# Edge network of a graph kernel: first layer summed in PSUM with edges along the columns, turned one-hots compared on VectorE

### What does this kernel compute?

```python
# 12,500 nodes x 96 features, 200,000 edges sorted by dst, all float32
h = relu(layernorm(x)); x = x + L0(h, src, dst)      # two layers of segment sums and matmuls, x / std
h = relu(layernorm(x)); x = x + L1(h, edge_index)    # mean over incoming edges
h = relu(layernorm(x)); x = x + L2(h, edge_index)    # three graph convolutions
h = relu(layernorm(x)); x = x + L3(h, ...)           # the edge network:

def _L3_gnn_ref(h, Wm1, bm1, Wm2, bm2, Wu1, bu1, Wu2, bu2, drop_mask, src, dst):
    e = jnp.concatenate([h[src], h[dst]], axis=-1)
    e = jax.nn.relu(e @ Wm1 + bm1) @ Wm2 + bm2
    e = e * drop_mask                                  # edge_attr_96, 200,000 x 96
    m = jax.ops.segment_sum(e, dst, num_segments=n)
    z = jnp.concatenate([h, m], axis=-1)
    return jax.nn.relu(z @ Wu1 + bu1) @ Wu2 + bu2
```

### What was edited?

The destinations of a group are now broadcast from DRAM to all 128 partitions (DROW, two buffers), and VectorE compares each with base + partition (PLACE), which gives the turned one-hots (OHT, two buffers) directly, in SBUF. TensorE no longer turns one-hots, and ScalarE no longer copies them. The first layer is summed in PSUM with the edges along the columns: the window times the turned one-hots (512 columns at a time), plus the gathered rows times the identity; VectorE's sum and TensorE's turning of that sum go. The hidden layer of group g+1 is issued ahead of the rest of group g. ScalarE writes the indices for group g+2 when the hidden layer of group g is in PSUM. The setup looks for tiles whose 128 edges all have one destination, and picks the fallback path of the aggregations if there is one. GpSimd's last node phase waits for the end of the edge network, since its buffer is now shared with the messages.

```diff
--- before.py
+++ after.py
...
@@ -141,9 +141,9 @@
         ATTR = [work[:, 2048 + k * TPG * D:2048 + (k + 1) * TPG * D] for k in range(2)]
-        OHT = work[:, 3584:3584 + GE]
-        MSG = work[:, 4608:4608 + TPG * D].rearrange("p (i f) -> p i f", i=TPG)
-        PRE = work[:, 5376:5376 + TPG * D].rearrange("p (i f) -> p i f", i=TPG)
+        OHT = [work[:, 3584 + k * GE:3584 + (k + 1) * GE] for k in range(2)]
+        DROW = [work[:, 8840 + k * GE:8840 + (k + 1) * GE].bitcast(I32) for k in range(2)]
+        MSG = work[:, 10888:10888 + TPG * D].rearrange("p (i f) -> p i f", i=TPG)
         RT = work[0:D + 1, 4 * CW + 2 * SW:4 * CW + 2 * SW + GE]
...
@@ -163,6 +163,7 @@
         PCOL = sb("PCOL", [P, 1])
+        PLACE = sb("PLACE", [P, GROUPS])
         SHIFT = sb("SHIFT", [P, P])
...
@@ -286,11 +284,11 @@
             sem(n) for n in ("x_idx", "x_sub", "x_oh", "x_sum", "x_acc"))
-        x_ld, x_turn, x_oht, x_q2e, x_add, x_pre, x_rel, x_out, x_msg = (
-            sem(n) for n in ("x_ld", "x_turn", "x_oht", "x_q2e", "x_add", "x_pre", "x_rel", "x_out", "x_msg"))
-        TURN_B, Q_B, PRE_B, OUT_B = (0, 4), (2, 3), (5, 6), (1, 7)
+        x_ld, x_turn, x_oht, x_pre, x_rel, x_out, x_msg = (
+            sem(n) for n in ("x_ld", "x_turn", "x_oht", "x_pre", "x_rel", "x_out", "x_msg"))
+        TURN_B, PRE_B, OUT_B = (0, 4), ((5, 6), (2, 3)), (1, 7)
         EWIN = PS[0:D, OUT_B[0], 4 * D:4 * D + WIN]
...
@@ -454,10 +452,24 @@
-            with sp.Fori(0, GROUPS // 2 - 1) as i:
+            def destinations(g, row, k):
+                if g is not None:
+                    sp.wait_ge(e_oht, g - 1)
+                sp.dma_start(DROW[k], t["dst"][bass.ds(row, GE)].rearrange("(a e) -> a e", a=1).to_broadcast([P, GE])
+                             ).then_inc(e_dst[k], 16)
+            sp.wait_ge(n_lo, 2 + 7 * NCH)
+            destinations(None, 0, 0)
+            for g in range(2):
+                edge_loads(g, g * GE, g)
+                destinations(None if g == 0 else 2, (g + 1) * GE, 1 - g)
+            with sp.Fori(1, GROUPS // 2 - 1) as i:
                 for k in range(2):
-                    edge_loads(i * 2 + k, (i * 2 + k) * GE, k)
+                    g = i * 2 + k
+                    edge_loads(g, g * GE, k)
+                    destinations(g + 1, (g + 1) * GE, 1 - k)
             edge_loads(GROUPS - 2, (GROUPS - 2) * GE, 0)
+            destinations(GROUPS - 1, LAST, 1)
             edge_loads(GROUPS - 1, LAST, 1)
...
@@ -628,6 +640,10 @@
             edge_network()
+            pool.wait_ge(e_oht, GROUPS)
+            pool.wait_ge(e_acc, 2 + GROUPS)
+            with pool.If(n_extra > 0):
+                pool.wait_ge(x_acc, 1 + 7 * EXTRA)
             node(7)
...
@@ -818,30 +834,29 @@
                 for b in range(2):
-                    last = act.activation(OHT[:, b * HE:(b + 1) * HE], PS[:, TURN_B[b], :], ACT.Copy)
+                    last = act.activation(OHT[0][:, b * HE:(b + 1) * HE], PS[:, TURN_B[b], :], ACT.Copy)
                 last.then_inc(done, 1)
-            def relu(v, pre, done):
+            def relu(v, k, pre, done):
...
                     act.wait_ge(pre, v + (b + 1))
-                    act.activation(RT[0:D, b * HE:(b + 1) * HE], PS[0:D, PRE_B[b], :], ACT.Relu,
+                    act.activation(RT[0:D, b * HE:(b + 1) * HE], PS[0:D, PRE_B[k][b], :], ACT.Relu,
                                    bias=bcols[:, 0:1]).then_inc(done, 1)
...
                 index(1, 1, 2, e_sum, e_idx)
-                copy_turned(1, e_turn, e_oht)
                 with act.Fori(0, GROUPS // 2 - 1) as i:
...
                         g = i * 2 + k
-                        relu(g * 2, e_pre, e_rel)
-                        index(g + 2, k, g * 2 + 2, e_add, e_idx)
-                        copy_turned(g + 2, e_turn, e_oht)
-                relu(GROUPS * 2 - 4, e_pre, e_rel)
-                copy_turned(GROUPS, e_turn, e_oht)
-                relu(GROUPS * 2 - 2, e_pre, e_rel)
+                        index(g + 2, k, g * 2 + 2, e_pre, e_idx)
+                        act.wait_ge(e_out, g * 2 + 2)
+                        relu(g * 2, k, e_pre, e_rel)
+                for g in (GROUPS - 2, GROUPS - 1):
+                    act.wait_ge(e_out, g * 2 + 2)
+                    relu(g * 2, g % 2, e_pre, e_rel)
...
@@ -934,6 +949,7 @@
                                    XTAB[:, 2, :].unsqueeze(2).to_broadcast([P, GROUPS, TPG]), ALU.subtract))
+            link(dve.tensor_scalar(PLACE[:, :], XTAB[:, 2, :], PCOL[:, 0:1], None, ALU.add))
             link(dve.memset(REL[0:MASKED, (GROUPS - 1) * TPG:GROUPS * TPG], FAR))
...
@@ -1019,6 +1035,11 @@
             link(dve.tensor_tensor(ok, ok, none, ALU.mult))
+            ends = md.rearrange("r (b e) -> r b e", e=P)
+            link(dve.memset(col[:, 6:7], 0.0))
+            link(dve.tensor_tensor(f3[:, 0:MB], ends[:, :, 0], ends[:, :, P - 1], ALU.is_equal))
+            link(dve.reduce_max(col[0:MR, 6:7], f3[:, 0:MB], AX))
...
@@ -1151,16 +1172,9 @@
-            def hidden_sum(k, v, q2e, done):
+            def messages(k, v, outs, done, first=0):
                 for b in range(2):
-                    dve.wait_ge(q2e, v + (b + 1))
-                    dve.tensor_tensor(PRE[:, 4 * b:4 * b + 4, :],
-                                      PS[:, Q_B[b], 0:4 * D].rearrange("p (i f) -> p i f", f=D),
-                                      G[:, k, 4 * b:4 * b + 4, 0:D], ALU.add).then_inc(done, 1)
-            def messages(k, v, outs, done):
-                for b in range(2):
-                    dve.wait_ge(outs, v + (b + 1))
+                    dve.wait_ge(outs, v + (b + 1 + first))
                     dve.tensor_tensor(MSG[:, 4 * b:4 * b + 4, :],
...
@@ -1279,27 +1291,30 @@
             def edge_network():
-                def hidden(g, k, pair):
-                    dve.wait_ge(e_rows[k], pair * (16 * TPG) + 16 * TPG)
-                    hidden_sum(k, g * 2, e_q2e, e_add)
+                def turned(g, k, pair):
+                    dve.wait_ge(e_dst[k], pair * 16 + 16)
+                    dve.wait_ge(e_pre, g * 2)
+                    dve.tensor_scalar(OHT[k].rearrange("w (i p) -> w i p", i=TPG),
+                                      DROW[k].rearrange("w (p i) -> w i p", i=TPG), PLACE[:, bass.ds(g, 1)], None,
+                                      ALU.is_equal).then_inc(e_oht, 1)
...
                     dve.wait_ge(e_attr[k], pair * 16 + 16)
-                    messages(k, g * 2, e_out, e_msg)
+                    messages(k, g * 2, e_out, e_msg, 2)
                 ready(6)
-                make(0, 0, 1, e_sum, e_oh)
-                make(1, 1, 2, e_sum, e_oh)
-                hidden(0, 0, 0)
+                for k in range(2):
+                    turned(k, k, 0)
+                    make(k, k, k + 1, e_sum, e_oh)
                 with dve.Fori(0, GROUPS // 2 - 1) as i:
...
                         g = i * 2 + k
+                        turned(g + 2, k, i + 1)
                         message(g, k, i)
-                        hidden(g + 1, 1 - k, i + k)
                         add(g, k, g, e_sum, e_acc, D, net=True)
...
                 message(GROUPS - 2, 0, GROUPS // 2 - 1)
-                hidden(GROUPS - 1, 1, GROUPS // 2 - 1)
                 add(GROUPS - 2, 0, GROUPS - 2, e_sum, e_acc, D, net=True)
...
@@ -1312,6 +1327,7 @@
             link(dve.reduce_max(col[:, 5:6], MULT[:, :], AX))
+            link(stt(out=col[:, 5:6], in0=col[:, 6:7], scalar=2.0 * MULT_MAX, in1=col[:, 5:6], op0=ALU.mult, op1=ALU.max))
...
@@ -1340,7 +1356,7 @@
             pe.sem_inc(n_tr, 2)
-            for s, v in ((a_sum, 2), (e_sum, 2), (f_sum, 2), (d_mm, AC)):
+            for s, v in ((a_sum, 2), (e_sum, 2), (f_sum, 2), (e_out, 2), (d_mm, AC)):
                 pe.sem_inc(s, v)
...
@@ -1472,22 +1488,15 @@
-            def q_to_edges(k, done):
-                for i in range(TPG):
-                    last = pe.matmul(PS[:, Q_B[i // 4], (i % 4) * D:(i % 4 + 1) * D], OHT[:, i * P:(i + 1) * P],
-                                     QW[:, k, :], start=True, stop=True)
-                    if i % 4 == 3:
-                        last.then_inc(done, 1)
-            def turn_hidden(v, added, done):
-                for i in range(TPG):
-                    if i % 4 == 0:
-                        pe.wait_ge(added, v + (i // 4 + 1))
-                    last = pe.transpose(PS[0:D, PRE_B[i // 4], (i % 4) * P:(i % 4 + 1) * P], PRE[:, i, :],
-                                        ident[:, :])
-                    if i % 4 == 3:
-                        last.then_inc(done, 1)
+            def hidden(k, done):
+                for b in range(2):
+                    bank = PRE_B[k][b]
+                    pe.matmul(PS[0:D, bank, :], QW[:, k, :], OHT[k][:, b * HE:(b + 1) * HE], start=True, stop=False)
+                    for i in range(4):
+                        last = pe.matmul(PS[0:D, bank, i * P:(i + 1) * P], G[:, k, 4 * b + i, 0:D], ident[:, :],
```

(46 more changed lines are left out.)

### Where does the old version spend its time?

How to read it: one execution, slowest core, us unless ns; L and a number is a source line. 1 busy time by engine, 2 the same in 40 slices (tenths; PEclk the granted TensorE clock), 3 DMA queues, 4 the chain that set the end, 5 groups by cost and what they waited for, 6 DMA issues and landing times.

```text
span 12102.3 us, 160926 instructions
## 1 busy us (share of the span) xinstructions
PE 7629.3 (63%) x53680; PEld 6667.5 (55%) x53680; DVE 2744.8 (23%) x4979; ACT 1342.2 (11%) x2810; POOL 8246.4 (68%) x8046
## 2 busy tenths in 40 slices
PE   0322222222248887788778878887888768888878
PEld 0211111121146676677667766776777667777776
DVE  3533331000021113211221111112111233333331
ACT  1000000000020002100110011002000222222221
POOL 3777777777747774677667767775777357777772
PEclk9555555555559997899889988997999678888887
DMA  7522221111114443344344434443444223333332
GB/s 223 195 61 59 59 57 23 23 23 23 23 25 117 114 114 85 110 115 113 105 116 113 116 88 114 113 116 85 117 114 115 83 75 79 77 76 77 77 77 59
DMA packets 609927, 1076.00 MB, mean 89 GB/s; under 512 B 246842, under 2 KB 249196, under 8 KB 609874
## 3 DMA queue, kind: packets, MB, share of 16 engines
q1 hardware_dynamic: 322194, 622.02, 17.7%
q0 software_dynamic: 254880, 371.42, 13.9%
q10 hardware_dynamic: 32800, 81.92, 1.8%
HBM read 934.62 MB, written 140.12 MB: 89 GB/s over the span
## 4 chain that ended last, share of the span: by engine, by line
POOL 47%; issue 26%; PE 14%; DMA 6%; DVE 3%; ACT 2%; SPq 1%; POOLq 0%; ACTq 0%; DVEq 0%
POOL G L504 41%; POOL amat L544 5%; PE PS L1542 5%; DMA G<-table,IDX 4%; PE PS L1465 4%; PE PS L1419 2%; DMA amat<-SVAL,SIDX 1%; PE PS L1437 1%; ACT work L679 1%; DMA xres<-work 1%; PE PS L1487 1%; SPq L337 1%; PE PS L1430 0%; DVE small L1071 0%; PE PS L1551 0%
## 5 line engine op out<-in xcount | busy, mean ns | idle before, releaser
L504 POOL DMA_INDIRECT G<-table,IDX x7056 | 7114.3, 1008 | 2301.1 <-issue 2231.0
L1465 PE MATMUL PS<-work,G 128*96 128x128 f32 (+1 forms) x10976 | 1883.6, 343 | 3442.8 <-DMA G<-table,IDX 2075.6
L1465 PEld LDWEIGHTS PS<-work,G 128*96 128x96 f32 (+1 forms) x10976 | 1723.5, 216 | 3605.6 <-DMA G<-table,IDX 2179.4
L1542 PE MATMUL PS<-PARTS,work 125*128 125x288 bf16 x25000 | 3174.6, 288 | 85.5 <-DMA work<-amat 85.5
L1542 PEld LDWEIGHTS PS<-PARTS,work 125*128 125x128 fp8e4 x25000 | 2462.8, 99 | 706.4 <-issue 87.1
L1152 DVE TENSOR_TENSOR AGG<-AGG,PS 96x128 f32 (+1 forms) x882 | 249.7, 283 | 6902.9 <-PE PS L1465 6803.5
L1147 DVE TENSOR_TENSOR work<-IOF,REL 128x1024 f32<-128x1024 f32 x882 | 1073.7, 1218 | 82.2 <-SPq L386 28.6
L544 POOL DMA_INDIRECT amat<-SVAL,SIDX x784 | 804.8, 1026 | 373.4 <-issue 340.7
L755 ACT ACTIVATE IDX<-SRC 128x8 int32 (+1 forms) x882 | 181.3, 206 | 6842.7 <-PE PS L1465 6828.2
L1419 PE MATMUL PS<-W,work 97*125 97x96 f32 (+1 forms) x1800 | 382.7, 407 | 255.0 <-ACT work L679 127.4
L1419 PEld LDWEIGHTS PS<-W,work 97*125 97x125 f32 (+1 forms) x1800 | 366.9, 317 | 279.3 <-ACT work L679 137.8
(11 more groups left out here) (172 smaller groups left out, 3890.0 us busy)
## 6 DMA issues: line engine op xcount, KB each, us to landing
work<-amat SPq DMA_DIRECT2D x1250, 320.0 KB
G<-table,IDX POOLq DMA_INDIRECT x7056
amat<-work ACTq DMA_DIRECT2D x50, 1600.0 KB, 14.0
work<-in_edge_attr_dram SPq DMA_DIRECT2D x196, 384.0 KB
work<-keys SPq DMA_DIRECT2D x98, 640.0 KB, 3.9
table<-work SPq DMA_DIRECT2D x70, 468.8 KB
xres<-work SPq DMA_DIRECT2D x30, 468.8 KB
work<-xres POOLq DMA_DIRECT2D x30, 468.8 KB, 4.4
```

The lines of the kernel that those rows point to most:

```text
L504: pool.indirect_dma_start(G[:, k, i, 0:D], None, table, bass.IndirectOffsetOnAxis(ap=IDX[:, k, i:i + 1], axis=0)).then_inc(done, 16)
L1465: last = pe.matmul(PS[0:rows, k, 0:WIN], G[:, k, i, 0:rows], OH[k][:, i, :], start=(i == 0), stop=(i == TPG - 1))
L1542: last = pe.matmul(PS[:, 2, 0:3 * D], AB[m][0:NP, jj * WIN:(jj + 1) * WIN].bitcast(FP8), PARTS[0:NP, j * 3 * D:(j + 1) * 3 * D], start=(j ...
```

### How fast was the old version?

| | us |
|---|---|
| median of 3 runs | 12,111.75 (12,100.65 to 12,125.25) |
| profiled execution, its own time | 12,104.0 |
| span of the profile | 12,102.3 |
| GpSimd busy over the span | 8,246.4 |
| TensorE matmul busy over the span | 7,629.3 |
| VectorE busy over the span | 2,744.8 |
| ScalarE busy over the span | 1,342.2 |
| edge network: first gather issued | 9,787.26 |
| edge network: last gather issued | 11,902.96 |
| edge network: last add to the accumulator ends | 11,911.8 |

### What was predicted before the run?

GpSimd's gather issue was taken to bound the edge network; 30 us of compare hold-up, about 1 us setup and about 3 us tail made +34 us, less up to 12 us of index waits: 12,135 us, range 12,055 to 12,225.

### Faster or slower?

Change in run time: +4.5%.

The changed kernel takes 12,659.87 us (median of 8 runs, 12,654.42 to 12,671.48), the kernel before 12,114.75 us (12,100.65 to 12,126.37): a ratio of 1.0452, 95% interval 1.0441 to 1.0463. It is 545 us slower.

A forecast was written before the change was run, and what follows sets the result against it.

The forecast's parts named there:

- The side: Whole kernel: slower was given 0.42, same 0.31, faster 0.27.
- GpSimd's gathers pace the edge network: Edge network: GpSimd's gather issue bounds the stage, 1,568 gathers needing about 1,960 of roughly 2,117 us.
- TensorE still fits: Edge network, per group: hidden layer about 3.8 us plus 3.8 us unchanged stays under 10.8 us.
- The estimate of 3.8 us for the hidden layer at the high clock: TensorE's new hidden layer: eight products of 0.24 us and two of four times that width, about 3.8 us.
- the low clock: TensorE, per group: about 15 us at the low clock, near what it needs now, in short spells.
- The second compare: VectorE's new 1,024-element compare: 0.6 us at the cast's rate; holding up a gather adds 0.15 us per group, 30 us.
- The traffic: Destination broadcasts, 0.5 MB per group, should not slow the issue; gathers are no slower at 113 GB/s than at 78.
- The tail: Behind the edge network's last gather: the change adds about 3 us.
- The strongest way named for the other side: Compares fall elsewhere in the gather cycle, catching fewer gathers; 0.3 us less per group gives 12,055 us; faster had 0.27.

### Why was the prediction wrong?

The forecast was 12,135 us with a range up to 12,225; the change made it 12,660. The side was right, but mainly for a reason that the forecast did not have, and the size was not. Its reading was that GpSimd's gathers pace the edge network at 10.8 us per group, that TensorE would need about 7.6 us per group at the high clock and so would fit, and that only about 34 us would be added.

**Main cause: a load that TensorE's new order no longer covers.** The step that failed is "TensorE still fits". The prediction added up TensorE's work and did not follow its waits in order. The changed kernel puts the hidden layer of group g+1 directly behind the message sums of group g-1, and the load of the window of destination rows that this hidden layer needs is released by just those sums. The load's whole way, about 4.3 us, is thus exposed in every group: TensorE waited 844.8 us for it, against 2.9 us in the kernel before, where the second layer and two rounds of turning stood between. The loop came to 13.57 us (hidden layer 5.2, second layer and the wait for messages 2.1, sums 2.0, load 4.3), longer than the 10.80 us of the gathers, and GpSimd waited 638.1 us for indices. With nothing changed but that load (released by the hidden layer that last read its buffer, and issued ahead of the attributes) the kernel took 12,220 us, 1.0100 times the kernel before instead of 1.0452. Issuing the window ahead of the attributes alone gave 1.0122, TensorE's old order, with VectorE's to match, 1.0080.

**The work itself did fit.** With the load released early TensorE waited 417.5 us for gathered rows in 2,000 us, so it was not the limit. The estimate of 3.8 us for the hidden layer at the high clock came out too, at 3.5 us in that kernel, but in part by luck: it was reckoned from products of 96 columns, and the new ones have 128 and 512. What the prediction set aside was the low clock, which it took to come in short spells. In the changed kernel such a spell fell on the hidden layer: it took 5.2 us, with a granted clock of 0.69 and 0.65 over its two halves, and over 4.5 us in every one of 146 groups. That is 1.7 of the loop's 13.57 us; at 3.5 us the loop would be 11.9 us, an estimate from these figures, still above the 10.80 us of the gathers. Why the clock falls there is not shown (see the last section).

**The second compare was mis-sized, and its cost hidden.** The prediction took it at 0.6 us and 0.15 us of hold-up per group. It took 1.155 us. In the changed kernel it cost the gathers next to nothing (0.3 us of excess in 1,200 us), because it ran while GpSimd was waiting for indices anyway. Once the load was out of the way it cost 0.55 us per group, of the 0.64 us by which a group was still longer than in the kernel before, and this is what is left: with the load early and the compare cut to an eighth the kernel took 12,062 us, 0.9958 times the kernel before. The size came from a contiguous cast of 1,568 elements in 0.98 us; this compare reads its input with a step of 8. Read straight, with the load early, it took 0.75 us, held up 0.15 us per group, and the kernel took 12,113 us (1.0008). The Trainium skill, page "SBUF — State Buffer", section "Who interferes with whom", says that a `tensor_scalar` in SBUF can enter a two-port mode and then locks GpSimd out of the shared ports, while the form that writes out its accumulator does not. The trace agrees: this compare stretched a gather from 0.95 to 1.70 us, and the accumulating compare of the first aggregation left its gather at 0.95 us. By the same section of the Trainium skill whichever of the two starts first has the ports for its whole instruction; here the trace differs, as this gather had started 0.42 us ahead of the compare and was held all the same. The same page of the Trainium skill has SBUF give full rate only to consecutive accesses within one 16-byte line ("Door 1: The DMA port swizzle"); a step of 8 four-byte elements leaves the line each time, and 1.15 us against 0.75 us agrees with that.

**The traffic was read rightly.** The prediction took it that 512 KB of broadcast per group would not slow the issue. With the broadcast cut to 16 KB the changed kernel took 12,661 us, as with all of it. That kernel's gathers do not set the pace; where they do, with the load early, the second compare cut to an eighth and the whole broadcast in place, the mean gather took 1,005 ns at 126 GB/s moved, against 1,031 ns at 77 GB/s in the kernel before.

**The tail was mis-sized.** From the end of the last gather to the last add it is 21.7 us instead of 7.9, +13.8 where 3 were forecast (+8.4 with the load early, 16.3 us). That is a small part of 545.

**The strongest way named for the other side** was that the compares might fall at another point of the gather cycle and catch fewer gathers. It does exist: with the load early and a small second compare the first compare's hold-up went from 0.65 us per group in the kernel before to 0.49. In the changed kernel it had fallen to 0.40, but the loop on TensorE hid it.

### What carries over to other kernels?

Before a stage is called paced by one engine, close every loop of the other in-order engines: for each instruction that waits on a load, find what releases the load and how much work stands between the two in the same engine's order, since with nothing between them the load's latency is added to each round. Release a buffer's refill by the buffer's last reader, and put the small load that is waited for first ahead of the big ones; where GpSimd's gathers set the pace, keep VectorE's SBUF-to-SBUF passes few, short and contiguous.

### What did the runs show of the hardware that was not expected?

- A compare of 1,024 elements with a step of 8 in its input took 1.15 us, with step 1 it took 0.75 us (medians, both from int32 to float32).
- The two compares hold a gather up in different ways. One with two inputs in SBUF delays a gather that starts inside it, which then ends 0.8 us after the compare. The one with a single input also catches a gather that has been running, which then ends 0.1 us after the compare (60 of the 102 gathers that it held between 10,000 and 11,200 us, in the kernel with the early load).
- A 48 KB window landed a median of 3.2 us after its issue with 384 KB of attributes ahead of it in the same queue, 1.9 us when issued first.
- In the changed kernel the lower clock fell on the hidden layer, behind the 4.3 us of idle time, and not on the second layer. The windows of the changed kernel over two halves of a hidden layer, the second layer behind them, and the idle time ahead (stretch, length, busy us and counts of PE, PEld, DVE, ACT and POOL, granted clock, DMA share, GB/s):

```profile
10704.40:10706.70 2.30, 2.30 (x9) 1.76 (x10) 0.00 (x0) 0.00 (x0) 1.69 (x3) 0.69 0.37 116
10707.00:10709.40 2.40, 2.40 (x10) 1.27 (x10) 0.00 (x0) 0.00 (x0) 0.31 (x1) 0.65 0.10 23
10709.50:10711.50 2.00, 1.99 (x19) 1.83 (x17) 1.61 (x2) 0.21 (x1) 0.60 (x1) 1.00 0.00 0
10700.00:10704.30 4.30, 0.00 (x0) 0.00 (x0) 1.42 (x2) 0.00 (x0) 3.38 (x4) 1.00 0.71 210
```

Part of each half ran at 1.2 GHz, the second layer all at 2.4 GHz, and the granted clock was still 1.00 over the idle time itself. Between 9,900 and 11,900 us every one of the 146 hidden layers of the changed kernel took over 4.5 us; in the kernel with the early load 80 of 175 did. The length of the wait does not settle it. The wide products have a median of 858 ns in the changed kernel and 592 ns in the kernel that issued the window first, where TensorE waited 2.5 us each time, but 885 ns with TensorE's old order, where it waited 1.5 us. What lets the clock fall is not shown; what it cost is 5.2 us for the hidden layer instead of 3.5.
